# Expert tiles taken in pairs under one stationary weight block, and the routing of the last batches moved among the pairs

### Which function is being tuned?

```
x = x + tanh(g_xattn) * xattn(ctx, layernorm(x), wq, wk, wv)
x = x + tanh(g_ffn)   * ffn(layernorm(x), Wg, W1, W2, W3)

def xattn(q, c, wq, wk, wv):          # batches of (256, 256), 16 of them
    Q, K, V = c @ wq, q @ wk, q @ wv
    return softmax(Q @ K.T) @ V

def ffn(x, Wg, W1, W2, W3):            # 4096 tokens, D = 256, H = 704, E = 8
    scores = x @ Wg.T
    top_scores, top_idx = top_k(scores, 2)
    gate = silu(einsum('td,ehd->teh', x, W1))
    up   = einsum('td,ehd->teh', x, W2)
    y    = einsum('teh,edh->ted', gate * up, W3)
    w    = einsum('tke,tk->te', one_hot(top_idx, E), top_scores)
    return einsum('te,ted->td', w, y)
```

### What was edited?

Two tiles of one expert form a pair. One stationary weight block is used for 256 moving rows, so a pair has 66 hidden matmuls of 256 columns, 8 transposes and two sets of 17 output matmuls. The results lie in PSUM banks 0 to 5, and both output products in bank 6. The output of a pair's first half runs at the end of the next step, that of its second half in the middle of the step after. There are 32 pairs: 8 written out, two turns of a loop of eight, 8 written out. Seven single tiles follow, in which the rows are stationary and the weights move (30 matmuls of 64 to 352 columns) and six fp32 transposes turn the hidden rows back. Batches 10 to 15 are routed beside pairs 0 to 6; the map of the other slots is made in pair 6, and all scatters, the padding rows and that map are awaited before pair 8 is gathered. The diff, cut to its core:

```diff
--- before.py
+++ after.py
...
+    PAIRS = 32
+    SINGLES = MOE_TILES - 2 * PAIRS
+    SLOTS = PAIRS + SINGLES
+    EARLY = 8
+    LATE_PAIRS = PAIRS - EARLY
+    LATE = 2 * LATE_PAIRS + SINGLES
     AT_STEP = {2: 0, 3: 1, 5: 2, 6: 3, 8: 4, 9: 5, 11: 6, 12: 7, 14: 8, 15: 9}
-    AT_TILE = {1: 10, 3: 11, 6: 12, 8: 13, 11: 14, 13: 15}
+    AT_PAIR = {0: 10, 1: 11, 2: 12, 3: 13, 4: 14, 5: 15}
...
+        g_ps = flat_ps[:, 0:KF * N2]
+        gl_ps = flat_ps[0:HL, KF * N2:KH * N2]
+        ul_ps = flat_ps[HL:P, KF * N2:KH * N2]
+        u_ps = flat_ps[:, KH * N2:KM * N2]
+        g1_ps = psum[:, 0:2, 0:HB]
+        u1_ps = psum[:, 2:4, 0:HB]
+        ht_ps = flat_ps[:, 4 * BANK:4 * BANK + KH * P]
+        xt_ps = bank[0].bitcast(F16).rearrange("p (h c s) -> p h c s", h=2, c=KD)
+        y_ps = [bank[6][:, h * D:(h + 1) * D] for h in range(2)]
+        x10_ps = bank[1].rearrange("p (c s) -> p c s", c=KD)
...
+        def pair(i):
+
+            return not isinstance(i, int) or i < PAIRS
+
+        def tiles(i, k4):
+
+            if pair(i):
+                return [(2 * i + h, i, 2 * k4 + h) for h in range(2)]
+            return [(PAIRS + i, (PAIRS + i) // 2, (PAIRS + i) % 8)]
+
+        def landed(i, j):
+
+            if pair(i):
+                return 32 * j + 32
+            return 16 * PAIRS + 16 * ((i - PAIRS) // 2 + 1)
...
+            written(-2, 0)
+            take(0, EARLY)
+            written(0, EARLY)
             planned()
-            with eng.Fori(0, turns) as r:
-                take(UNROLL * r + PEELED, UNROLL)
+            with eng.Fori(0, 2) as r:
+                take(UNROLL * r + EARLY, UNROLL)
                 for u in range(UNROLL):
-                    step(UNROLL * r + PEELED + u, UNROLL // 2 * r + (PEELED + u) // 2, (PEELED + u) % 4, u, lambda m: True)
-            take(last, MOE_TILES - last)
-            for i in range(last, MOE_TILES + 2):
-                peeled(i, i - last)
+                    step(UNROLL * r + EARLY + u, UNROLL // 2 * r + (EARLY + u) // 2, u % 4, u, lambda m: True)
+            take(PAIRS - UNROLL, UNROLL)
+            written(PAIRS - UNROLL, PAIRS)
+            take(PAIRS, SINGLES)
+            written(PAIRS, SLOTS + 1)
...
+                if isinstance(i, int) and i == EARLY - 2:
+                    pads()
+                    all_rows()
                 if on(i + 2):
 
                     wait_alone(sp, s_id, i + 1)
-                    at = sp.value_load(row_i[0:1, bass.ds(i + 2, 1)], min_val=0, max_val=E * REGION - P)
-                    sp.dma_start(xg[:, k, :], xs[bass.ds(at, P), :]).then_inc(s_row[k], 16)
-                if isinstance(i, int) and PEELED - E // 2 <= i < PEELED:
-                    for half in range(2):
-                        pad(2 * (i - (PEELED - E // 2)) + half)
-            over_moe_tiles(sp, moe_step, planned=all_rows)
+                    for h, (t, _, _) in enumerate(tiles(i + 2, (k4 + 2) % 4)):
+                        at = sp.value_load(row_i[0:1, bass.ds(t, 1)], min_val=0, max_val=E * REGION - P)
+                        sp.dma_start(xg[:, k, h, :], xs[bass.ds(at, P), :]).then_inc(s_row[k], 16)
+            over_slots(sp, moe_step)
...
+            def add_rows(i, k4):
+
+                for t, half, t8 in tiles(i, k4):
+                    if t8 % 2 == 0:
+                        if not (isinstance(t, int) and t == 0):
+                            pool.wait_ge(s_add[1], 16 * half)
+                    else:
+                        pool.wait_ge(s_add[0], 16 * half + 16)
+                    wait_alone(pool, s_y_copied, t + 1)
+                    pool.indirect_dma_start(
+                        out=out[:, :], out_offset=bass.IndirectOffsetOnAxis(ap=id_s[:, t8:t8 + 1], axis=0),
+                        in_=y_s[:, t8 % 4, :], in_offset=None, compute_op=ALU.add).then_inc(s_add[t8 % 2], 16)
+            for i in range(EARLY):
+                if i + 1 in AT_PAIR:
+                    second_deviations(AT_PAIR[i + 1])
+                    low_rows(AT_PAIR[i + 1])
+                if i in AT_PAIR:
+                    scatter(AT_PAIR[i])
+                add_rows(i, i % 4)
...
+                if pair(i):
+                    act.activation(act_g[HL:P, KF * N2:KH * N2], gl_ps, ACT.Silu,
+                                   scale=w_unscale[0:HL, 0, bass.ds(expert[u], 1)].bitcast(F32))
+                    act.activation(act_g[:, 0:KF * N2], g_ps, ACT.Silu,
+                                   scale=w_unscale[:, 0, bass.ds(expert[u], 1)].bitcast(F32)).then_inc(s_silu, 1)
+                else:
+                    act.activation(act_g[:, 0:H].rearrange("p (b h) -> p b h", b=2), g1_ps, ACT.Silu,
+                                   scale=w_unscale[:, 0, bass.ds(expert[u], 1)].bitcast(F32)).then_inc(s_silu, 1)
 
             def copy_turned(i, k):
+                n = N2 if pair(i) else P
                 act.wait_ge(s_xt, i + 1)
-                act.activation(xg_t[:, k], xt_ps, ACT.Copy).then_inc(s_xgt, 1)
-
-            def high(i, k4):
-                act.wait_ge(s_hmul, i + 1)
-                act.activation(hid_p[k4][:, 0:KH * P], hid, ACT.Copy).then_inc(s_hi, 1)
...
+            def high(i, k):
+                if pair(i):
+                    act.wait_ge(s_hmul, i + 1)
+                    act.activation(hid_p[k][:, 0:KH * N2], hid, ACT.Copy).then_inc(s_hi, 1)
+                else:
+                    act.wait_ge(s_ht, i - PAIRS + 1)
+                    act.activation(hid_p[k][:, 0:KH * P], ht_ps, ACT.Copy).then_inc(s_hi, 1)
+
+            def copy_product(i, k4, h):
+
+                t, half, t8 = tiles(i, k4)[h]
+                act.wait_ge(s_y, t + 1)
+                act.wait_ge(s_wsum, i + 1)
+
+                if not (isinstance(t, int) and t < 4):
+                    act.wait_ge(s_add[t8 % 2], 16 * (half - 1))
+                act.activation(y_s[:, t8 % 4, :], y_ps[t8 % 2], ACT.Copy, scale=wsum[:, t8:t8 + 1]).then_inc(s_y_copied, 1)
 
             def moe_step(i, j, k4, u, on):
                 k = k4 % 2
                 at = i if isinstance(i, int) else None
+                if at == 0:
+                    copy_probs(B - 1)
                 if on(i):
                     gate(i, u)
-                    if at == 0:
-                        copy_probs(B - 1)
-                    if at in AT_TILE:
-                        copy_rows(AT_TILE[at])
-                    if on(i + 1):
-                        copy_turned(i + 1, 1 - k)
-                    high(i, k4)
-                    if at in AT_TILE:
-                        norm_rows(AT_TILE[at])
-                    if at == 0 or at == 1:
-                        store_rows(B - 2 + i)
-                elif on(i + 1):
+                if on(i - 2) and pair(i - 2):
+                    copy_product(i - 2, (k4 - 2) % 4, 1)
+                if at in AT_PAIR:
+                    copy_rows(AT_PAIR[at], x10_ps)
+                if on(i + 1):
                     copy_turned(i + 1, 1 - k)
-                if on(i - 2):
-                    act.wait_ge(s_y, i - 1)
-                    act.wait_ge(s_wsum, i - 1)
-
-                    if not (isinstance(i, int) and i < 6):
-                        act.wait_ge(s_add[k], 16 * (j - 2))
-                    w4 = (k4 + 2) % 4
-                    act.activation(y_s[:, w4, :], y_ps[k], ACT.Copy, scale=wsum[:, w4:w4 + 1]).then_inc(s_y_copied, 1)
+                if on(i) and pair(i):
+                    high(i, k)
...
             def to_hidden(chunks, e, k):
 
                 for j in chunks:
-                    at = j * P if j < KH else 2 * BANK + (j - KH) * P
                     for q, w_part in enumerate((0, 1)):
                         for c in range(KD):
                             for x_part in range(2 - w_part):
-                                ins = pe.matmul(flat_ps[:, at:at + P], w12[w_part][:, c, bass.ds(e * (2 * H) + j * P, P)],
+                                ins = pe.matmul(flat_ps[:, j * N2:(j + 1) * N2], w12[w_part][:, c, bass.ds(e * (2 * H) + j * P, P)],
                                                 xg_t[:, k, x_part, c, :], start=(q == 0 and c == 0 and x_part == 0),
                                                 stop=(q == 1 and c == KD - 1))
                 return ins
 
+            def to_hidden_rows(dst, at, n, e, k):
+
+                for q, (x_part, w_part) in enumerate(PARTS):
+                    for c in range(KD):
+                        ins = pe.matmul(dst, xg_t[:, k, x_part, c, 0:P], w12[w_part][:, c, bass.ds(e * (2 * H) + at, n)],
+                                        start=(q == 0 and c == 0), stop=(q == len(PARTS) - 1 and c == KD - 1))
+                return ins
+
             def turn_gathered(i, j, k):
 
-                pe.wait_ge(s_row[k], 16 * j + 16)
-                for h in range(2):
-                    for c in range(KD):
-                        at = h * (D // 2) + c * (P // 2)
```

(213 more changed lines are left out.)

212 lines of the change are left out of this document (102 added, 110 removed).

### What does the profiler show before the change?

The page is one execution under the profiler, slowest core; times in us unless marked ns, Lnnn a source line. Parts: engine busy times, 40 slices in busy tenths (PEclk is TensorE's granted clock), DMA queues, the critical chain, the costliest instruction groups (busy, mean ns, idle before and its releaser), DMA issues.

```text
span 792.1 us, 22425 instructions
## 1 busy us (share of the span) xinstructions
PE 701.4 (89%) x7087; PEld 586.6 (74%) x7088; DVE 345.5 (44%) x1041; ACT 363.2 (46%) x609; POOL 247.8 (31%) x245
## 2 busy tenths in 40 slices
PE   6888889987889988899997997999799799799994
PEld 5777778766777777787886885888688688678873
DVE  3588877866445444353331332233233233323331
ACT  3878878764334333343442443343244244334341
POOL 3346656462353444421211212112111121211213
PEclk9999999998899999899998999899999899989998
DMA  8466766641132222232221222122122112212212
GB/s 261 127 201 219 222 201 234 195 145 50 58 81 48 57 57 58 63 81 50 36 43 24 36 43 37 23 42 36 27 41 38 29 36 43 36 23 43 36 31 27
DMA packets 52409, 62.14 MB, mean 78 GB/s; under 512 B 7632, under 2 KB 46160, under 8 KB 52304
## 3 DMA queue, kind: packets, MB, share of 16 engines
q1 hardware_dynamic: 34656, 38.15, 16.1%
q0 software_dynamic: 13296, 18.23, 13.3%
q10 hardware_dynamic: 4352, 4.20, 1.5%
HBM read 36.90 MB, written 23.66 MB: 76 GB/s over the span
## 4 chain that ended last, share of the span: by engine, by line
PE 70%; issue 9%; ACT 7%; DVE 7%; another core or an unknown queue 4%; DMA 2%; POOL 1%; POOLq 0%; SPq 0%; ACTq 0%; DVEq 0%
PE psum L868 46%; PE psum L931 17%; PE psum L762 3%; PE psum L879 2%; DMA w_in<-in_W3T 2%; ACT w_hi L677 1%; ACT arena L640 1%; DVE w_lo L971 1%; DVE w_lo L964 1%; ACT w_hi L653 1%; PE psum L800 1%; ACT w_hi L649 1%; ACT w_hi L686 1%; ACT arena L701 1%
## 5 line engine op out<-in xcount | busy, mean ns | idle before, releaser
L868 PE MATMUL psum<-arena,w_hi 128*128 128x128 f16 x3124 | 328.0, 230 | 45.8 <-issue 32.4
L868 PEld LDWEIGHTS psum<-arena,w_hi 128*128 x3124 | 201.2, 101 | 94.5 <-issue 54.1
L868 PE MATMUL psum<-arena,w_lo 128*128 128x128 f16 x1562 | 252.1, 225 | 0.3
L584 POOL DMA_INDIRECT out<-w_in,id_s x71 | 110.7, 1559 | 372.7 <-ACT w_in L736 339.0
L868 PEld LDWEIGHTS psum<-arena,w_lo 128*128 x1562 | 147.1, 100 | 15.3 <-issue 2.5
L1211 DVE SCALAR_TENSOR_TENSOR arena<-psum,h_unit,arena 64x128 f32<-64x128 f32 x71 | 25.3, 357 | 243.6 <-ACT arena L701 240.8
L931 PE MATMUL psum<-w_hi,arena 128*128 x781 | 115.1, 276 | 2.2 <-issue 2.2
L699 ACT ACTIVATE arena<-psum,w_unscale 64x128 f32<-64x128 f32 x71 | 25.7, 361 | 194.1 <-PE psum L868 194.1
L705 ACT ACTIVATE arena<-psum 128x512 f16<-128x512 f16 x71 | 42.4, 597 | 135.1 <-PE psum L879 96.7
L1223 DVE SCALAR_TENSOR_TENSOR arena<-psum,h_unit,arena 128x640 f32<-128x640 f32 x71 | 62.8, 884 | 62.5 <-PE psum L868 39.0
L931 PEld LDWEIGHTS psum<-w_hi,arena 128*128 128x128 f16 x781 | 74.8, 96 | 20.0 <-issue 5.3
(11 more groups left out here) (144 smaller groups left out, 687.0 us busy)
## 6 DMA issues: line engine op xcount, KB each, us to landing
xa<-rows_by_expert SPq DMA_DIRECT2D x71, 136.0 KB
w_in<-in_W1T SPq DMA_DIRECT2D x8, 704.0 KB
w_in<-in_W3T SPq DMA_DIRECT2D x8, 640.0 KB
w_in<-in_W2T SPq DMA_DIRECT2D x8, 640.0 KB
arena<-in_ctxT SPq DMA_DIRECT2D x16, 256.0 KB, 6.5
xa<-in_x SPq DMA_DIRECT2D x16, 256.0 KB, 6.3
out<-xa ACTq DMA_DIRECT2D x16, 256.0 KB
out<-w_in,id_s POOLq DMA_INDIRECT x71, 3.8
```

What stands on the lines that cost most here:

```text
L584: pool.indirect_dma_start(out=out[:, :], out_offset=bass.IndirectOffsetOnAxis(ap=id_s[:, k4:k4 + 1], axis=0), in_=y_s[:, k4, :], in_offset ...
L868: ins = pe.matmul(flat_ps[:, at:at + P], w12[w_part][:, c, bass.ds(e * (2 * H) + j * P, P)], xg_t[:, k, x_part, c, :], start=(q == 0 and c ...
```

### What were the times without the change?

| | before |
|---|---|
| median of 3 runs | 791.05 us (790.34 to 792.5) |
| profiled execution, its own time | 793.84 us |
| its span | 792.1 us |
| granted TensorE clock, mean | 0.955 |
| PE busy | 701.4 us (89%) |
| ScalarE, VectorE, GpSimd busy | 363.2, 345.5, 247.8 us |
| hidden matmuls, line 868 (high and low weights) | 328.0 + 252.1 us busy |
| output matmuls, line 931 | 115.1 + 62.8 us busy |
| scatter-adds, line 584 | 110.7 us busy, 71 of them |

### What happened to the run time?

Change in run time: -16.6%.

The changed kernel takes 660.12 us (median of 4 runs, 657.43 to 661.32), the kernel before 790.84 us in the runs beside it. The ratio is 0.8339, with a 95% interval of 0.8309 to 0.837: 130.7 us less, where the forecast was 95 less and the range ended at 670.

What follows compares the result with a forecast made beforehand. The prediction took TensorE as the bound where the change acts: 791 us, less 80 for pairing and 20 for loop stalls, plus 10 for routing, less 5 for the drain, gave about 696 us, range 670 to 724.

Steps and rivals of the forecast that it cites:

- the price of columns: Steady tiles: a hidden matmul takes 77 ns for 128 columns, an output one 124 ns for 256, 1.6 times as much.
- 7.7 us for its 66 hidden matmuls: Hidden matmuls of a pair, priced at the output matmuls' rate: 7.3 to 8.2 us instead of 10.2, taken as 7.7.
- the forecast's 2.5 us a pair: Steady stretch: a pair takes about 12.5 us instead of 15.0, which removes 80 us over 32 pairs.
- a stall of 5.7 us behind each of six turns: Loop over tiles: turns shrink from six to two, so three or four stalls fewer, 20 us less.
- the denser routing: Last six batches' routing falls on six pairs instead of sixteen tiles, 75 us instead of 130: 10 us lost.
- The two scatter-adds of a pair: Strictly one after another, they take 10.7 us against a pair of 12.5, so they fit with little slack.
- the drain behind the last tile: After the last single tile, output follows its hidden part by one step and not two: 5 us less.
- no gain from the seven single tiles: The seven single tiles at the end move fewer columns but add six fp32 transposes: no gain.
- a ring of waits in every pair: TensorE waits in each pair: 15.5 us a pair, 20 for routing pairs, about 800 us; chance of slower 0.05.

### Why was the prediction wrong?

The forecast was 696 us with a range of 670 to 724; the kernel takes 660.12 us. The direction and TensorE as the bound were right, the size was not: 130.7 us gained instead of 95. By the stages of the profiled executions, which lie 132.6 us apart, the miss is made up of 25 us for the pairs behind the routing, 10 us for the stalls and 3.5 us for the end, less 1 us lost ahead of the first tile.

**What bounds a tile.** The prediction read 77 ns for a matmul of 128 columns and 124 ns for one of 256 as the price of columns: twice the columns for 1.6 times the time. From that price it put a pair at 12.5 us. This is the step that failed. The main cause of the measured gain is another: in the kernel before TensorE waited for its own sequencer, which works out the address of each weight block from the expert's number. It ran 4103 register instructions between 7087 matmuls, 44 of them for the 66 hidden matmuls of each tile, and a pair lets two tiles share each address. Four measurements show it. With the hidden weights' address constant and nothing else changed, the old kernel took 644.14 us and its hidden matmuls 56 ns. With the register instructions kept and their values set to zero it took 790.86 us, as before. With the new kernel's pairs cut into halves of 128 columns that share addresses it took 666.99 us, so the wide operand itself is worth only 6.9 us. With an address worked out for each half, which adds 1412 register instructions to the halved pairs, it took 724.15 us. Of the 130.7 us, 57.2 are thus the shared hidden addresses and 6.9 the width. The other 67 us separate the kernel before from the one whose halves work out their own addresses, and no run parts them. By the two traces (69.9 us apart) 31 us are a pair of 13.6 us against two tiles of 14.9, 24 us the turns and the entry of the loop, 7 us the routing stretch, 7 us the end and 1 us the first stage. Part of this may be the same cause again, since that kernel has 3549 register instructions and the kernel before 4103, but that was not tested.

The Trainium skill, TensorE: Matmul & The Clock Gate, section "Wait — 56ns, not 53.3ns?", states a spacing of N / 2.4 GHz plus about 2.5 ns at full clock. By that rule 256 columns take 109 ns and 128 take 56; both agree with the traces, 109 ns in the changed kernel and 56 ns once the register instructions are gone. The same page of the Trainium skill, section "Back-to-back issue gap", gives about 81 ns for a sustained stream of weight load and matmul at N = 128. The kernel before looks like it, with 77 ns, but the run with constant addresses holds 56 ns in the same stream, so here the measurement decides against it.

**The pair.** Forecast 7.7 us for its 66 hidden matmuls and 4.2 for its output sets, 12.5 us in all; measured 7.20, 3.72 and 11.37. The output matmuls were priced at their old 124 ns, but that was also the sequencer's pace: nothing in them was changed and they fell to 109 ns, as they did in the kernel before once the hidden weights' address was constant (17 in 1.86 us). In the 24 pairs behind the routing this gives 85 us where the forecast's 2.5 us a pair would give 60.

**The stalls.** The prediction counted a stall of 5.7 us behind each of six turns and forecast 20 us for three or four fewer; measured about 30. The old loop had five, since nothing is jumped back to behind the last turn, and the changed kernel has one. A turn cost 6.9 us, not only its stall, since the work behind it ran at the lower granted clock (0.50 for the first 2.6 us behind one of them). The four that went away give 28 us, and the entry of the old loop the rest. What made them is the length of the loop's body with its register instructions: with the constant address the same loop stalled 0.3 to 0.4 us a turn.

**The routing.** The first sixteen tiles were forecast to gain 20 us by pairing and to lose 10 by the denser routing. They gained 9.9, so the net was right, but by luck, since both of its terms were too small: at the steady pace eight pairs take 91 us and they took 138.2, while the old sixteen tiles took 148.1 against 119. Pairing was thus worth 28 us there, and what the routing adds grew by 18, from 29 to 47 us. The six pairs beside the last six batches, given 75 us by the prediction, took 102.5. The prediction named the scatters and adds as short of time but did not add up the chain that they form on GpSimd, which takes 19.1 us a turn and set the pace of pairs 3 to 5. With its scatters issued ahead of the low rows the changed kernel took 639.23 us.

**The adds in the steady stretch.** The two scatter-adds of a pair, one after the other, were forecast to fit with little slack, and they did: landing takes 4.4 us in the median instead of 3.8, yet TensorE shows no gap in a pair of 11.37 us.

**The end.** Forecast 5 us less for the drain behind the last tile, and no gain from the seven single tiles; measured 8.5 us less. From the first single tile to its last hidden matmul the changed kernel took 45.7 us where the seven tiles before took 51.0: the first two single tiles took 8.5 and 8.2 us, the others 6.33. The drain behind them shrank by only 3.3 us, from 16.1 to 12.7.

**The other side.** The prediction's rival was a ring of waits in every pair (products copied, adds landed, rows gathered) that would bring it to 15.5 us. Behind the routing it did not form: there a pair takes 11.37 us.

### What carries over to other kernels?

Before pricing a matmul by its columns, see whether two shapes fit one line of columns over clock. If the narrow one lies far above it, and an unchanged wide one is slow too, the engine is being fed too slowly: look between the matmuls for register instructions that the profile's page does not count as busy, and count them per matmul. Sharing one computed address between two matmuls was here worth 57.2 us and making one matmul of the two another 6.9 us. The same instructions can also lengthen a loop's body until its turns stall. And before moving work beside a shorter stretch, add up the chain of every engine in it, one that looks idle included.

### What did the runs show that was not expected?

- A register instruction among TensorE's matmuls cost 40 ns when 1412 were added to the halved pairs (57.2 us over the whole kernel; in a pair behind the routing 2.1 us for 44, 47 ns each). When 3124 were taken from the kernel before it was 47 ns (146.8 us, the loop's stalls included), and 38 ns in a steady tile (1.69 us for 44), whose matmuls then ran at 56 ns.
- The stall at a loop's turn came and went with the length of the body, but did not grow with it: a body of 1876 recorded TensorE instructions stalled 5.4 to 5.7 us at each of five turns, the changed kernel's of 2235 stalled 4.1 us, those of the halved pairs (3291 and 3645) 4.8 and 5.1 us, and one of about 1522 only 0.3 to 0.4 us, with no packet on the instruction queue while it ran. The Trainium skill, Runtime: NRT & Kernel Launch, section "Instruction fetch mechanics", says that a taken branch whose target lies outside the window of instructions held forces a fetch before execution goes on; the trace agrees, with packets at the start and near the end of the stall in the kernel before, and 86 of them in the whole kernel against 30. Where exactly the limit lies between 1522 and 1876 no run shows.
- Weight loads of 128 by 128 are hidden behind matmuls of only 128 columns at full granted clock: 132 loads and matmuls took 7.37 us, against 7.20 for 66 of twice the columns.
